# Attention with a channel mix on one core: every turn written out, and a group's value products issued as one lot

## What was changed

All turns are written out, one after the other, on every engine, with no loop. The empty instructions beside waits on a register are gone with it. The three lots of a group become one, issued at the step at which the third one was; it goes over the keys in tiles 0, 1, 3, 2, and the four heads follow each other within a tile. The buffers of the exponentials grow from 4 to 8, indexed by the step and the turn's parity, and one lot is waited for where it was three. The tables are unchanged.

```diff
-    NPB = 4
+    NPB = 8
...
-    LOTS = [(g * GS + a, g * GS + z) for g in range(GROUPS) for a, z in ((0, 2), (2, 4), (4, 5))]
+    LOTS = [(g * GS, (g + 1) * GS) for g in range(GROUPS)]
...
-    def alone(eng):
-        eng.nop(nofuse=True)
...
-        def run(eng, turn):
-            for b in range(-2, 3):
-                turn(b, b % 2)
-            with eng.Fori(1, (BATCH - 4) // 2) as i:
-                turn(i * 2 + 1, 1)
-                turn(i * 2 + 2, 0)
-            for b in range(BATCH - 3, BATCH + 1):
+        def run(turn):
+            for b in range(-2, BATCH + 1):
                 turn(b, b % 2)
...
-                tiles = probs[:, j % NPB, :, :]
+                tiles = probs[:, (NS * parity + j) % NPB, :, :]
...
-                    act.wait_ge(lot_done, NL * p + 3 * (m + 1))
+                    act.wait_ge(lot_done, NL * p + m + 1)
...
-                g = n // 3
-                if n % 3 == 0:
-                    wait(pe, o_copied, GROUPS * b + g)
+                wait(pe, o_copied, GROUPS * b + n)
                 pe.wait_ge(masked, NS * b + end)
                 todo = []
                 for j in range(first, end):
                     kind, pair = STEPS[j]
-                    for part, (at, at_pair, tile) in enumerate(score_parts(kind, pair)):
+                    for at, at_pair, tile in score_parts(kind, pair):
                         for u in range(2):
-                            todo.append((part if kind == 1 else 0, j, u, at, at_pair, tile))
-                todo.sort(key=lambda x: x[0])
-                for _, j, u, at, at_pair, tile in todo:
+                            todo.append((j, u, at, at_pair, tile))
+
+                todo.sort(key=lambda x: (0, 1, 3, 2)[x[4]])
+                for j, u, at, at_pair, tile in todo:
                     quad = (at_pair % 2) * 2 + u
-                    head = 4 * g + quad
+                    head = 4 * n + quad
```

More of the change, by code:

```diff
@@ L155, in has @@
     def has(batch):
-        return not isinstance(batch, int) or 0 <= batch < BATCH
+        return 0 <= batch < BATCH
     def early(batch, n):
-        return isinstance(batch, int) and batch < n
+        return batch < n
     def wait(eng, sem, value):
-        if not (isinstance(value, int) and value <= 0):
+        if not (value <= 0):
             eng.wait_ge(sem, value)
-    def alone(eng):
-        eng.nop(nofuse=True)
     ctx = ExitStack()
@@ L261, in load_x @@
             def load_x(p, parity):
-                sp.dma_start(x_in[parity][:, :, :], x[bass.ds(p, 1), :, :].rearrange("b (t p) d -> p (b t) d", p=P)
+                sp.dma_start(x_in[parity][:, :, :], x[p:p + 1, :, :].rearrange("b (t p) d -> p (b t) d", p=P)
                              ).then_inc(x_loaded, 16)
@@ L282, in stack @@
                     sp.wait_ge(score_filled, NS * (p - 1))
-                    alone(sp)
                 for kind, dst, src, terms, done in (("q", q_stack[parity], split_a, (0, 0, 1), q_stacked),
@@ L295, in turn @@
             def turn(b, parity):
-                if has(b + 2) and not (isinstance(b, int) and b == -2):
+                if has(b + 2) and not (b == -2):
                     sp.wait_ge(rows_ready, TILES * (b + 2))
-                    alone(sp)
                     if has(b):
                         sp.wait_ge(x_used, TILES * (b + 1))
-                        alone(sp)
                     load_x(b + 2, parity)
@@ L308, in turn @@
                         sp.wait_ge(drained["op", m], b)
-                        alone(sp)
-                    sp.dma_start(out[bass.ds(b - 1, 1), :, :].rearrange("b (t p) d -> p (b t) d", p=P),
+                    sp.dma_start(out[b - 1:b, :, :].rearrange("b (t p) d -> p (b t) d", p=P),
                                  total[:, :, :]).then_inc(stored, 16)
-            run(sp, turn)
+            run(turn)
             sp.wait_ge(stored, 16 * BATCH)
@@ L324, in work @@
                         pool.wait_ge(filled["oc", 1], p - 2)
-                        alone(pool)
                     elif not early(p, 1):
                         pool.wait_ge(filled["xT", 1], p)
-                        alone(pool)
                 if kind == "rows":
                     pool.wait_ge(rstd_ready, p + 1)
-                    alone(pool)
                     nc.gpsimd.tensor_scalar(rows[:, m, :], x_in[parity][:, m, :], neg_mean[:, m:m + 1], rstd[:, m:m + 1],
@@ L360, in work, with mask @@
                                             ALU.add).then_inc(x_used, 1)
-            def mask(b, j):
+            def mask(b, j, parity):
                 kind = STEPS[j][0]
                 pool.wait_ge(exp_done, NS * b + j + 1)
-                alone(pool)
-                tiles = probs[:, j % NPB, :, :]
+                tiles = probs[:, (NS * parity + j) % NPB, :, :]
                 if kind == 2:
@@ L378, in turn @@
                     if has(b):
-                        mask(b, j)
+                        mask(b, j, parity)
                     for kind, m, ahead in POOL_WORK.get(j, []):
-                        if has(b + ahead) and not (kind in ("rstd", "rows") and isinstance(b, int) and b == -2):
+                        if has(b + ahead) and not (kind in ("rstd", "rows") and b == -2):
                             work(kind, m, b + ahead, (parity + ahead) % 2)
@@ L400, in _ @@
             nc.gpsimd.memset(v_ones[1][:, :, :, :], 1.0).then_inc(v_cleared[1], 1)
-            run(pool, turn)
+            run(turn)
         @block.scalar
@@ L461, in work, with exps @@
                         act.wait_ge(filled["ot", TILES - 1], p)
-                    act.wait_ge(lot_done, NL * p + 3 * (m + 1))
+                    act.wait_ge(lot_done, NL * p + m + 1)
                     nc.scalar.copy(o_cols[:, m, :], attn[:, :]).then_inc(o_copied, 1)
-            def exps(b, j):
+            def exps(b, j, parity):
                 lots_before = lot_of[j - NPB] + 1 if j >= NPB else lot_of[NS + j - NPB] + 1 - NL
@@ L468, in exps @@
                 act.wait_ge(score_filled, NS * b + j + 1)
-                nc.scalar.activation(probs[:, j % NPB, :, :], score[:, :, :], ACT.Exp).then_inc(exp_done, 1)
+                nc.scalar.activation(probs[:, (NS * parity + j) % NPB, :, :], score[:, :, :], ACT.Exp).then_inc(exp_done, 1)
             def turn(b, parity):
-                if isinstance(b, int) and b == 0:
+                if b == 0:
                     act.wait_ge(weights_split, len(weight))
@@ L475, in turn @@
                     if has(b):
-                        exps(b, j)
+                        exps(b, j, parity)
                     for kind, m, ahead in ACT_WORK.get(j, []):
@@ L485, in _ @@
             act.wait_ge(x_cols_cleared, 1)
-            run(act, turn)
+            run(turn)
         @block.vector
@@ L545, in work @@
                     dve.wait_ge(bn_ready, TILES * p + m + 1)
-                    alone(dve)
                     nc.vector.bn_aggr(mean_var[:, m, :], stats[:, m, :]).then_inc(moments_ready, 1)
@@ L574, in turn @@
                     for kind, m, ahead in DVE_WORK.get(j, []):
-                        if has(b + ahead) and not (kind in ("stats", "moments", "ln") and isinstance(b, int) and b == -2):
+                        if has(b + ahead) and not (kind in ("stats", "moments", "ln") and b == -2):
                             work(kind, m, b + ahead, (parity + ahead) % 2)
@@ L593, in _ @@
             dve.wait_ge(consts_ready, 6)
-            run(dve, turn)
+            run(turn)
         @block.tensor
@@ L623, in maxima @@
                     pe.wait_ge(q_stacked, STACK_DMAS * (batch + 1))
-                    alone(pe)
                     pe.wait_ge(k_stacked, STACK_DMAS * (batch + 1))
-                    alone(pe)
                     if early(batch, 2):
@@ L670, in lot @@
                     kind, pair = STEPS[j]
-                    for part, (at, at_pair, tile) in enumerate(score_parts(kind, pair)):
+                    for at, at_pair, tile in score_parts(kind, pair):
                         for u in range(2):
-                            todo.append((part if kind == 1 else 0, j, u, at, at_pair, tile))
-                todo.sort(key=lambda x: x[0])
-                for _, j, u, at, at_pair, tile in todo:
+                            todo.append((j, u, at, at_pair, tile))
+                todo.sort(key=lambda x: (0, 1, 3, 2)[x[4]])
+                for j, u, at, at_pair, tile in todo:
                     quad = (at_pair % 2) * 2 + u
-                    head = 4 * g + quad
+                    head = 4 * n + quad
                     ins = nc.tensor.matmul(attn[32 * quad:32 * quad + VW, tile * P:SEQ],
-                                           v_ones[parity][:, tile, head, :], probs[:, j % NPB, u, at:at + SEQ - tile * P],
+                                           v_ones[parity][:, tile, head, :], probs[:, (NS * parity + j) % NPB, u, at:at + SEQ - tile * P],
                                            start=(tile == 0), stop=(tile == 2), skip_group_check=True)
```

(4 more changed lines are left out.)

## The program it belongs to

```python
xn = _layernorm(x, axis=-1)
x = x + attention(xn) + channel_mix(xn)

# attention
q, k, v = (jnp.einsum('hkd,bsd->bhsk', w, xn) for w in (q_w, k_w, v_w))
scores = jnp.einsum('bhqk,bhsk->bhqs', q, k) / sqrt(16)
scores = jnp.where(causal, scores, -inf)
attn = softmax(scores, axis=-1)
out = jnp.einsum('hdv,bhsv->bsd', o_w, jnp.einsum('bhqs,bhsk->bhqk', attn, v))

# channel mix, x_prev is xn one token earlier
xr = mu_r * xn + (1 - mu_r) * x_prev
xk = mu_k * xn + (1 - mu_k) * x_prev
out = sigmoid(xr @ W_r) * (square(relu(xk @ W_k)) @ W_v)
```

## Where the time went without the edit

| what | value |
|---|---|
| time, median of 3 runs | 1881.73 us (1879.0 to 1887.54) |
| time of the profiled execution | 1887.24 us |
| span of the profiled execution | 1885.1 us |
| granted TensorE clock, mean | 0.975 |
| TensorE matmul, busy | 1736.9 us (92%) |
| VectorE, busy | 1405.6 us (75%) |
| ScalarE, busy | 1125.1 us (60%) |
| GpSimd, busy | 993.9 us (53%) |
| instructions | 45109 |
| instruction queues, moved | 2.23 MB and 0.81 MB |

### Its profile

How to read it: one execution, slowest core, us unless ns; L and a number is a source line. 1 busy time by engine, 2 the same in 40 slices (tenths; PEclk the granted TensorE clock), 3 DMA queues, 4 the chain that set the end, 5 groups by cost and what they waited for, 6 DMA issues and landing times.

```text
span 1885.1 us, 45109 instructions
## 1 busy us (share of the span) xinstructions
PE 1736.9 (92%) x13568; PEld 1132.6 (60%) x13568; DVE 1405.6 (75%) x5195; ACT 1125.1 (60%) x1608; POOL 993.9 (53%) x1518
## 2 busy tenths in 40 slices
PE   4899999999999999999999999999999998999986
PEld 3556666565665666666565665666666565666653
DVE  4777878777877777778777787777877677887762
ACT  3466666665665656666565666656656566666643
POOL 6356655555654546645555555556645455555521
PEclk9899999999999999999999999999999999999988
DMA  4331223332223332223331233331223331233300
GB/s 129 81 78 54 64 69 91 92 91 60 56 69 91 91 92 57 58 69 91 92 91 48 56 80 92 91 90 53 65 69 91 92 84 39 71 82 91 80 13 23
DMA packets 68395, 140.24 MB, mean 74 GB/s; under 512 B 7744, under 2 KB 42688, under 8 KB 68160
## 3 DMA queue, kind: packets, MB, share of 16 engines
q1 hardware_dynamic: 65856, 136.15, 28.0%
q10 hardware_dynamic: 2304, 1.05, 0.2%
HBM read 18.61 MB, written 16.78 MB: 19 GB/s over the span
## 4 chain that ended last, share of the span: by engine, by line
PE 81%; DVE 7%; issue 5%; ACT 4%; POOL 1%; DMA 1%; SPq 0%; DVEq 0%; ACTq 0%; POOLq 0%
PE bank L604 36%; PE attn L678 16%; PE top L638 13%; PE score L656 9%; ACT probs L469 4%; DVE top L565 4%; PE bank L722 3%; PE bank L704 2%; DVE maxes L565 1%; DVE split_a L495 1%; PE bank L740 1%; SPq L292 0%; DMA k_stack<-split_b 0%; DMA x_in<-x 0%; POOL k_stack L398 0%
## 5 line engine op out<-in xcount | busy, mean ns | idle before, releaser
L565 DVE CUSTOM_DVE_ANT_0 top<-top,causal 128x512 f32<-128x512 f32 (+3 forms) x2048 | 950.7, 521 | 428.8 <-PE top L638 425.5
L469 ACT ACTIVATE probs<-score 128x1024 f32<-128x1024 f32 x640 | 658.3, 1029 | 472.0 <-PE attn L678 327.5
L372 POOL TENSOR_SCALAR_AFFINE_SELECT probs<-probs 128x256 f32<-128x256 f32 (+1 forms) x896 | 416.1, 478 | 834.3 <-ACT probs L469 831.0
L638 PE MATMUL top<-k_stack,q_stack 63*128 63x512 f32 (+3 forms) x2048 | 371.2, 379 | 52.3 <-issue 32.0
L678 PE MATMUL attn<-probs,v_ones 128*17 128x512 f32 (+3 forms) x4096 | 359.5, 447 | 1.0 <-POOL probs L372 1.0
L638 PEld LDWEIGHTS top<-k_stack,q_stack 63*128 63x128 f32 x2048 | 190.3, 186 | 233.9 <-issue 119.4
L656 PE MATMUL score<-q_stack,k_stack 64*128 64x512 f32 (+3 forms) x2048 | 294.4, 332 | 26.9 <-ACT probs L469 25.6
L565 DVE DVE_READ_ACCUMULATOR2_ANT maxes<- 128x1 f32 x2048 | 290.0, 142 | 0.0
L656 PEld LDWEIGHTS score<-q_stack,k_stack 64*128 64x128 f32 x2048 | 183.3, 188 | 52.1 <-ACT probs L469 48.2
L678 PEld LDWEIGHTS attn<-probs,v_ones 128*17 128x17 f32 x4096 | 82.3, 97 | 141.5 <-issue 86.9
L604 PE MATMUL bank<-xs,w_q 128*128 128x512 f32 x384 | 109.7, 423 | 9.2 <-POOL xs L336 9.2
(11 more groups left out here) (77 smaller groups left out, 2052.2 us busy)
## 6 DMA issues: line engine op xcount, KB each, us to landing
q_stack<-split_a SPq DMA_DIRECT2D x192, 256.0 KB, 4.5
k_stack<-split_b SPq DMA_DIRECT2D x192, 256.0 KB, 6.0
x_in<-x SPq DMA_DIRECT2D x32, 512.0 KB, 3.7
out<-total SPq DMA_DIRECT2D x32, 512.0 KB, 2.9
q_stack<-shifts ACTq DMA_DIRECT2D x128, 8.0 KB
probs<-wq_t SPq DMA_DIRECT2D x1, 256.0 KB, 3.8
probs<-wk_t SPq DMA_DIRECT2D x1, 256.0 KB, 4.0
probs<-wv_t SPq DMA_DIRECT2D x1, 256.0 KB, 3.9
```

Of the source, the lines that this page charges most:

```text
L372: ins = nc.gpsimd.affine_select(out=view, in_=view, compare_op=ALU.is_ge, fill=0.0, base=0, pattern=[[0, view.shape[1]], [1, P]], channel_ ...
L469: nc.scalar.activation(probs[:, j % NPB, :, :], score[:, :, :], ACT.Exp).then_inc(exp_done, 1)
L565: ins = nc.vector.tensor_tensor_reduce(out=part, in0=part, in1=causal[:, SEQ - keys:SEQ], scale=1.0, scalar=LOWEST, op0=ALU.add, op1=ALU.m ...
L638: ins = nc.tensor.matmul(top[u][:, at:at + keys], qs[rows_of, at_pair, tile * P:(tile + 1) * P], ks[rows_of, at_pair, 0:keys], start=True, ...
```

## Measured

The edit cost 4.9% of the run time.

The changed kernel takes 1976.19 us (median of 4 runs, 1973.41 to 1984.98) against 1884.63 us in the runs beside it: a ratio of 1.0493, with a 95% interval of 1.0442 to 1.0544. It is slower by some 92 us.

What follows compares the result with a forecast made beforehand. The prediction took TensorE as the bound, busy for 1736.9 of 1885.1 us, with VectorE close behind. From 1882 us it took 60 for the loop and 0 for the lots, giving 1822 us, range 1785 to 1855.

Steps and rivals of the forecast that it cites:

- The loop: At the loop's edges on TensorE: halt and cold clock cost 60 to 70 us over 12 to 14 edges, nearly all recovered.
- The overlap within a lot: In a group's value products on TensorE: one run overlaps two more tails, about 0.25 us a group, 30 us over 128.
- the lots come out about even: Merged lots: VectorE running dry costs 25 to 60 us, about offset by the overlap's 30 us, net 0.
- The buffers: Exponentials' buffers: doubling them also ends some of ScalarE's waits for the products; no size given.
- The way to the other side: VectorE starved over 0.7 us in every group and fetch stalls in straight-line code give 1900 us; chance of slower 0.06.

## Afterwards

### Why the prediction was wrong

**The outcome.** The kernel became slower by about 92 us because the merged lots (the products of a group's exponentials with its values) took TensorE's work out of the steps in which it covered its waits for the other engines, VectorE above all. With the lots put back to three and everything else of the change kept, the kernel took 1775.23 us instead of 1976.19 us: the merging alone costs 201 us. The other two parts are gains: writing the turns out brings 54 us (1829.19 us, against 1883.42 us of the kernel before beside it), and the 8 buffers another 54 us (1829.19 to 1775.23 us). The sum is -54 - 54 + 201 = +93 us. The shares hold in this order: with the lots already merged and 8 buffers, writing out brings 78 us (2054.48 to 1976.19 us).

**The loop: right.** The prediction took 60 us off for the halts at the loop's edge and the slow clock behind them, 5.2 us for each of 12 to 14 edges. Writing out the turns alone brought 54 us; a turn that met an edge took 59.15 us before, one that met none 54.90 us, and the written-out ones take 54.53 us. The loop has 13 iterations (35 turns, nine of them outside it; the description of the kernel before gives 14), so 12 edges between them, and 12 x 4.25 us = 51 us fits the 54. The sixteen value products that the prediction read as slow behind an edge are sixteen records, so eight products; the ratio of their times stays as it was read. TensorE's waits without a releaser at the maxima fell from 32.0 to 0.3 us in the changed kernel, and the straight-line code shows no other stall of this kind there. The Trainium skill ("Runtime: NRT & Kernel Launch", Instruction fetch mechanics) says that instructions are fetched ahead only in sequence and that a taken branch to a place not yet fetched must wait for it; the trace agrees, with 2.63 us of idle time without a releaser at an edge and none in its place now, though no row names a fetch as its cause.

**The overlap within a lot: right.** The prediction gave 0.25 us a group. From the start of a lot to the next matmul, three lots took 0.98 + 0.99 + 0.56 us and the one takes 2.28 us, 0.25 us less, or 32 us over 128 groups.

**The step that failed: "the lots come out about even".** The prediction saw that the lots would leave the short steps, where they covered the maxima that VectorE reads, that VectorE would run dry beside the long lot, and that TensorE may lead it by one step only. It priced this at 0.2 to 0.5 us a group, 25 to 60 us, and set the overlap's 30 us against it. Measured, the cost net of the overlap is 201 us, or 1.57 us for each of 128 groups; with the 0.25 us that the lot did save, it is 1.8 us a group, some four to nine times the price. Three things were left out of it:

- VectorE's load was averaged. In a stretch of five of the twenty steps that handle a sequence (steps 6 to 10) it was busy for 11.50 of 13.45 us, which looks like room. But the maxima of a step can be read only after TensorE made them, and the next can be made only after they were read, so time that VectorE misses during the lot is not made up: it sat idle for 2.31 us beside the lot (0.52 us at the same place with three lots), then worked without a break, and TensorE waited for it in the thin steps behind. VectorE's idle time before maxima grew from 309.8 us (three lots, 8 buffers) to 513.8 us (one lot). With VectorE reducing only the last 128 keys of each of the maxima, the merging costs 87 us instead of 201.
- A lot also hid the reply times of single operations. At step 0 a transpose needs a PSUM bank that VectorE empties only after the step's maxima. A lot of 1.06 us ran there; without it the wait grew from 0.82 to 1.80 us in each turn (26.3 to 55.9 us in all). This remains with less work on VectorE (31.2 against 1.0 us).
- A wait is paid twice where the clock falls behind it. After 1.80 us of standing still, matmuls that take 1.67 us took 2.92 us in one turn, at a granted clock of 0.50, and 2.05 us in the next, but 1.66 us in an earlier one. A turn (one sequence) takes 57.95 us where the clock is full throughout and 59.69 us later on, where its mean is 0.96; with three lots it takes 53.13 us. So 4.8 us of the loss in a turn are there at the full clock, and the slow clock adds 1.7 us in 21 turns, some 37 of the 201 us.

**The buffers: seen, not counted.** The prediction said that more buffers end some of ScalarE's waits and gave that no number. They bring 54 us: with 4 buffers ScalarE waited 263.0 us for a lot to free a buffer, and TensorE 32.3 us for the exponentials, which falls to 5.8 us with 8.

**The way to the other side.** The prediction named starved VectorE, by over 0.7 us a group, as the way to 1900 us, but only together with fetch stalls in straight-line code. The first came, larger (1.8 us a group), and the second did not; its chance of 0.06 was far too low for a mechanism that the rows already showed, with VectorE at 11.50 of 13.45 us.

### What to carry to other kernels

Small pieces of work that are spread over a bound engine's steps are also the cover for its round trips to other engines. Before they are gathered into one run, list for each step that loses its piece what that step waits for, and how long the reply takes; the average load of the other engine says little where neither engine may lead the other by more than one step. The fastest kernel with the whole computation was the change with three lots kept: written-out turns and 8 buffers took 1775.23 us.

### What the runs showed of the hardware

Not expected was that the clock also fell soon after two waits with work between them: in the changed kernel TensorE was idle for 0.63 and 0.39 us, and the granted clock of the stretch of 3.6 us behind was 0.58, so that twelve matmuls took 2.49 us. In the turn before, behind the same two waits, the same twelve matmuls took 1.67 us. The longer wait of 1.80 us behaved alike: the six matmuls behind it took 2.92 us in one turn and 1.66 us in another. What decides between the two cases is not shown by these runs.
